# One-hots of the late sums made on GpSimd instead of VectorE in a two-layer graph network

**Profiler page.** The page is one execution under the profiler, slowest core; times in us unless marked ns, Lnnn a source line. Parts: engine busy times, 40 slices in busy tenths (PEclk is TensorE's granted clock), DMA queues, the critical chain, the costliest instruction groups (busy, mean ns, idle before and its releaser), DMA issues. The chain is left out here.

```text
span 5194.4 us, 113902 instructions
## 1 busy us (share of the span) xinstructions
PE 3682.1 (71%) x23652; PEld 2753.8 (53%) x23757; DVE 3390.2 (65%) x10241; ACT 2664.5 (51%) x6780; POOL 3356.2 (65%) x3412
## 2 busy tenths in 40 slices
PE   1486767788788778787675477777777777777774
PEld 1365555666666666666664344444444444444442
DVE  6385557888788878887556655555555555555555
ACT  0141113444444434444662277777777777777774
POOL 2277777777777777777000477777777777777771
PEclk8598778999999999999996655555555555555555
DMA  4775337776787656665654422232222222222224
GB/s 117 161 199 146 94 91 190 206 188 165 185 214 199 163 156 171 165 168 151 177 162 117 116 78 78 78 81 75 76 75 76 76 75 79 76 76 76 76 75 111
DMA packets 581960, 654.34 MB, mean 126 GB/s; under 512 B 95392, under 2 KB 513047, under 8 KB 581621
## 3 DMA queue, kind: packets, MB, share of 16 engines
q1 hardware_dynamic: 395183, 391.56, 29.2%
q0 software_dynamic: 109344, 227.28, 15.8%
q10 hardware_dynamic: 77094, 32.50, 2.4%
HBM read 459.58 MB, written 191.43 MB: 125 GB/s over the span
## 5 line engine op out<-in xcount | busy, mean ns | idle before, releaser
L1211 POOL DMA_INDIRECT message_rows<-m_rows,m_place x1664 | 1706.8, 1026 | 546.4 <-issue 472.1
L1633 POOL DMA_INDIRECT g_rows<-h_rows,g_place x1664 | 1598.7, 961 | 579.8 <-issue 420.6
L1802 PE MATMUL g_ps<-g_rows,g_member 128*128 128x129 f32 x3328 | 1200.2, 495 | 419.1 <-ACT g_member L1872 226.4
L1802 PEld LDWEIGHTS g_ps<-g_rows,g_member 128*128 128x128 f32 x3328 | 833.0, 311 | 710.5 <-issue 323.3
L1120 ACT COPY m_rows<-m_ps_rows 128x512 f32<-128x512 f32 x416 | 243.5, 585 | 1379.1 <-DMA message_rows<-m_rows,m_place 1157.3
L1872 ACT ACTIVATE g_member<-g_away,g_weight,g_minus 128x128 f32<-128x128 f32 x1664 | 819.9, 493 | 60.4
L1734 DVE SCALAR_TENSOR_TENSOR acc<-acc,g_shrink,g_ps 128x129 f32 x1664 | 577.6, 347 | 371.5 <-DVE acc L1734 192.7
L1057 PE MATMUL m_ps_sum<-m_back,m_match 128*128 128x128 f32 x4992 | 668.0, 284 | 155.4 <-DVE sum_rows L939 78.0
L1057 PEld LDWEIGHTS m_ps_sum<-m_back,m_match 128*128 128x128 f32 x4992 | 597.1, 194 | 191.0 <-DVE sum_rows L939 105.4
L1867 ACT ACTIVATE g_away<-iota,dst_cols 128x128 f32<-128x128 f32 x1664 | 644.4, 387 | 0.0
L1041 PE MATMUL m_ps_rows<-node_rows,m_member 128*128 x3328 | 518.2, 303 | 147.9 <-issue 133.8
(11 more groups left out here) (282 smaller groups left out, 4687.8 us busy)
## 6 DMA issues: line engine op xcount, KB each, us to landing
m_back<-message_rows SPq DMA_DIRECT2D x416, 387.0 KB
m_wide<-item_dst SPq DMA_DIRECT2D x416, 128.0 KB
g_wide<-item_dst SPq DMA_DIRECT2D x104, 512.0 KB
message_rows<-zero SPq DMA_DIRECT2D x350, 129.0 KB, 6.3
m_high<-item_high SPq DMA_DIRECT2D x416, 87.0 KB
message_rows<-m_rows,m_place POOLq DMA_INDIRECT x1664
g_rows<-h_rows,g_place POOLq DMA_INDIRECT x1664
p_pre<-pre_rows SPq DMA_DIRECT2D x14, 448.0 KB, 3.9
```

Of the source, the lines that this page charges most:

```text
L1211: pool.indirect_dma_start(k.table_d[:], bass.IndirectOffsetOnAxis(place[:, r, t:t + 1], 0), rows[:, r, t, :], None).then_inc(landed[r], 16)
L1633: pool.indirect_dma_start(rows[:, r, j, 1:D + 2], None, k.h1_d[:], bass.IndirectOffsetOnAxis(place[:, r, j:j + 1], 0)).then_inc(row_in[r], 16)
L1802: pe.matmul(ps[:, j % BANKS, 0:D + 1], member[:, j % SLOTS], rows[:, r, j, 0:D + 1], start=True, stop=True).then_inc(summed, 1)
```

**Starting point.**

| | before |
|---|---|
| median of 3 runs | 5222.61 us (5217.12 to 5222.89) |
| profiled execution | 5196.06 us |
| its span | 5194.4 us |
| busy PE, DVE, ACT, POOL | 71%, 65%, 51%, 65% |
| late loop in the span | from about 2450 to 2706 us |

**Task.**

```python
h = relu(layernorm(x))
x_col = h[dst]
neigh = x_col * sigmoid(x_col @ Wa_w + Wa_b)          # one row per edge
aggr = segment_sum(neigh, src, num_segments=12500)
x = x + tanh(h @ Wn_w + Wn_b + aggr @ Wg_w + Wg_b)
# second layer: attention over the same edges, softmax per destination
```

**Modification.**

`choose` leaves VectorE's late loop. GpSimd, after its wait for all scattered rows, runs a loop of its own over the same 27 steps. It makes the three one-hots of each group in three instructions, each comparing the column numbers with one scalar per partition, and counts up the same semaphore `extras` that TensorE waits for. In the steps ahead of the late loop VectorE makes them as before.

```diff
             with dve.Fori(LATE, SUMS) as i:
                 for r in range(RING):
-                    choose(i, r)
                     add(RING * i + r - 2, r % 2)
...
             for r in range(RING):
                 pool.wait_ge(landed[r], 16 * W * STEPS)
+            pool.wait_ge(extras, RING * LATE)
+
+            def choose(i, r):
+
+                h = RING * i + r
+                pool.wait_ge(back_in[r], 16 * (i + 1))
+                pool.wait_ge(totals, PG * (h - 1))
+                pool.sem_inc(turns, 1)
+                for n in range(MINE):
+                    op = pool.tensor_scalar(match[:, r % 2, n], k.iota[:], chunks[:, r, n, D:D + 1], None, ALU.is_equal)
+                op.then_inc(extras, 1)
+            with pool.Fori(LATE, SUMS) as i:
+                for r in range(RING):
+                    choose(i, r)
```

**Effect.** Run time stayed within half a per cent, down by 0.21%.

| | before | after |
|---|---|---|
| median | 5222.41 us (5217.12 to 5230.6, 8 runs) | 5208.67 us (5204.5 to 5215.85, 8 runs) |
| profiled execution | 5196.06 us | 5207.29 us |
| its span | 5194.4 us | 5205.7 us |
| late sums: last scatter issued to first matmul of the next stage | 239.6 us | 239.2 us |
| median of the 1664 scatters on GpSimd | 969 ns | 958 ns |

After / before is 0.9979, 95% interval 0.9970 to 0.9988: 11 us faster (6 to 16), where 27 were forecast. The profiled execution of before was unusually short (its first scatter came at 250.8 us, against 262.5 in the changed kernel and 261.1 in a second trace of the kernel before), so the two spans must not be subtracted. The stretch that the change acts on repeats to 0.2 us in two traces of the kernel before, and it did not get shorter.

A forecast was written before the change was run, and what follows sets the result against it. The prediction took VectorE to bound the late sums: 2471 + 108 x 1.9 + 3 = 2679 for their end, against 2705.9, or 27 us less. It forecast 5196 us, range 5172 to 5245.

The forecast's parts named there:

- VectorE sets the pace of the late sums: In the stretch after the scatter, VectorE paces each group at 2.23 us; TensorE needs 1.62 and ScalarE 1.60.
- GpSimd's three one-hots hide: In the late sums, GpSimd's three at 0.3 to 0.45 us with waits make 1.2 to 1.6, below VectorE's time.
- Taking 0.55 us of one-hots off VectorE brings a group from 2.23 us to 1.9: Per late group, number loading comes into the open: 0.71 us idle plus 1.15 of adds, 1.9 with the loop's branch.
- Four groups lose their overlap, about 3 us given back: Four groups were chosen during the last row sends; GpSimd is the sender, so all 108 come after, costing some 3 us.
- The stretch ends 27 us earlier: The late sums after the scatter end at 2679 instead of 2705.9, 27 us less.
- The other stages only move up: The stages behind the late sums should only start earlier; no further size was given.
- Slower if the compare takes 0.8 us: GpSimd's compare at 0.8 us, not 0.3, paces late groups at 2.7 us; kernel about 5282 us; slower at 0.18.

**Why the forecast went the right way and was wrong in size and in cause.**

The main cause of the 11 us (ratio 0.9979, 0.9970 to 0.9988) is not the moved work. The change puts an instruction of a new kind, a compare with a column of scalars, into GpSimd's program. In all four kernels that have it (the changed one and three others) a scatter took 958 ns at the median; in the four traces of the three kernels that have not, 969 to 972. There are 1664 of them, in a stretch of 2216 us of which GpSimd is busy with them or on its way to the next for 2179. With one such compare added to the kernel before, behind the last scatter, and no one-hot moved, the kernel took 5186.82 us against 5204.09: 0.9971 (0.9960 to 0.9982), as much as the whole change or more. With a loop of fills in the same place the ratio was 0.9996 (0.9987 to 1.0005) and the scatters kept 972 ns; 19.8 of the 20.9 us between the traces of these two kernels lie between first and last scatter. How the presence of the instruction shortens the scatters was not found, and no other new kind of instruction was tried. Nor does the gain always reach the whole time: a kernel with the change in 24 of the 27 late steps had scatters of 958 ns and took 5227.67 us against 5224.13, as its attention stage behind was 19 us longer in the trace, for a reason that is open.

Point by point:

- *VectorE sets the pace of the late sums (the 108 groups left behind the last scatter), and GpSimd's three one-hots hide.* Right, the second narrowly. A compare took 0.60 us, not the 0.3 to 0.45 read off a select, so three take 1.75 us a group; that is still below VectorE's pace, and TensorE hardly ever waited for GpSimd (1.3 us in 225).
- *Taking 0.55 us of one-hots off VectorE brings a group from 2.23 us to 1.9.* This is the step that failed. A group went from 2.19 us in the steady loop (2.23 was a mean over the stretch with its start) to 2.11. The forecast put the load of tile numbers at 0.45, the idle time seen behind the one-hots, and at 0.71 in the open, as it stood ahead of the last adds, which are outside the loop. The load takes 0.74 to 0.77 us in VectorE's sequencer, begins 0.1 us after the one-hots, and runs beside them: the one-hots were almost wholly hidden. In the open it leaves 0.86 to 0.91 us of idle time ahead of the adds in the loop and 1.2 where the loop turns, not 0.71. With the number loads taken out of the loop, the kernel with VectorE's one-hots fell to 1.90 us a group and that with GpSimd's to 1.99. The load is shown to be the pace before, and with it gone the move is a loss: the kernel before without the loads took 0.9950 of its time (0.9931 to 0.9969), the changed kernel without them 0.9975 (0.9965 to 0.9986).
- *Four groups lose their overlap, about 3 us given back.* Right in kind. From the first late sum behind the stall to the last, 104 groups took 226.0 us before and 108 took 226.1 after. The four extra groups eat the faster pace.
- *The stretch ends 27 us earlier.* From the last scatter to the next stage it went from 239.6 to 239.2 us. The late sums start 4.6 us sooner behind the last scatter, and a wait that the forecast did not have gives that back: GpSimd's drain at the end of the stage (an instruction of its sequencer, for which the next stage waits), 8.6 us that used to run under the sums, now ends 3.9 us behind the last add. With the one-hots of the last two steps (and of the first) back on VectorE the gap was 0.3 us and the stretch 234.3.
- *The other stages only move up.* Wrong, and this is where the measured gain lies: the scatters ahead of the change got shorter. In three other kernels varied in the late loop, the attention stage behind it took 8 to 19 us longer in the trace than in the kernel before; in the changed kernel's trace it was 1 us longer, so no part of its result is seen there, but no late-loop gain of a few us can be read off the whole time.
- *Slower if the compare takes 0.8 us.* It took 0.60, short of that.

**What to carry to other kernels.**

An engine's idle time behind an instruction is not the price of what its sequencer does there: a load of numbers into registers runs beside the engine's work, so look up the load itself and its start, and price the gain of moving work by what then remains in line. Before crediting a small gain to the place of the edit, compare that place in both traces; here it moved by 0.4 us while a stage that the edit does not touch gave the gain, and a kernel with one stray instruction of the new kind shows it. An engine that did DMAs by indirection and then takes on late work carries its drain, here 8.6 us, to the end of the stage.

**What the runs showed of the hardware.**

- The median of an indirect scatter on GpSimd went with whether its program holds a TENSOR_SCALAR compare behind the scatters: 958 ns with, 969 to 972 without, in eight traces of seven kernels. The gathers of the attention stage did not follow it (944 to 947 ns in all).
- GpSimd's drain behind 1664 scatters takes about 8.6 us whenever it comes (8.556 us right behind them; 10.16 us where it begins 1.6 us before the last compare ends; 8.91 us with the fills, where it begins 72 us behind the last scatter and 0.3 us before the last fill ends). In three stages without indirect DMAs on GpSimd it took 0.03 to 0.04 us.
- A compare of 128x128 with a column took 0.60 us on GpSimd (0.62 in the kernel with one alone), twice the 0.29 us of its select over the same size.
- Loading three numbers from SBUF to VectorE's registers took 0.74 to 0.77 us in the late sums.
